# Counting the experts' rows in half tiles, with a shared first tile split over the two column halves of TensorE

## The edit

An expert's rows are counted in units of 64. Where the experts before it end on an odd number of halves, the expert's first tile begins with the preceding expert's last half tile (its first 64 rows), and holds 64 rows of its own. The last expert is rounded up so that the sum fills whole tiles. The first tile of experts 1 to 7 is always computed as two matmuls of 64 columns of the stationary operand each, one in each column half of TensorE. The lower one takes its weights at an address from a register (`parity`), the preceding expert's or the expert's own; the weight buffers of even and odd experts are now one buffer `W`, whose second half holds attention's buffers before. The tile that spans two experts is loaded in two halves, and the scales and shares of its rows are blended by two masks. The plan on VectorE is a prefix sum in three steps in place of eight, followed later by the row numbers ("places"). In the attention part, the four scatters of a batch are spread over GpSimd's next phase instead of issued together, and the loads of x and ctx stand earlier in SyncE's phase.

```diff
+        self.W = sb("W", [128, 2, 3, 2, 4096], F16)
+        self.wh = {(p, m): self.W[:, p, m] for p in range(2) for m in range(3)}
...
+    def both(parity, e, out, rows, w, wp, cols, start, stop):
+
+        if parity is None:
+            return pe.matmul(out, rows, m.wh[(e % 2, w)][:, wp, cols], start=start, stop=stop)
+        pe.matmul(out[0:64, :], rows[:, 0:64], m.W[:, bass.ds(parity, 1), w, wp, cols], start=start, stop=stop,
+                  tile_position=(0, 0), skip_group_check=True)
+        return pe.matmul(out[64:128, :], rows[:, 64:128], m.wh[(e % 2, w)][:, wp, cols], start=start, stop=stop,
+                         tile_position=(0, 64), skip_group_check=True)
...
         if e is not None:
+            parity = steps.parity if mark == "first" else None
...
-                        last = pe.matmul(m.psum[:, 2 * j + w, :], m.xT[:, 4 * xp + k, :], m.wh[(e % 2, w)][:, wp, c:c + 512],
-                                         start=(k == 0 and xp == 0 and wp == 0), stop=(k == 3 and xp == 1))
+                        last = both(parity, e, m.psum[:, 2 * j + w, :], m.xT[:, 4 * xp + k, :], w, wp, slice(c, c + 512),
+                                    start=(k == 0 and xp == 0 and wp == 0), stop=(k == 3 and xp == 1))
...
         if e2 is not None:
+            parity = steps.parity if mark == "second" else None
...
-    def load_rows(rows, to):
-        sp.dma_start_transpose(out=to, in_=m.Xs[rows, :].bitcast(F16)[:, 0:1024]).then_inc(S["rows_in"], 16)
-        sp.dma_start(m.xm[:, :], m.Xs[rows, 512:ROW]).then_inc(S["rows_in"], 16)
+    def load_rows(rows, to, part=slice(0, 128)):
+        sp.dma_start_transpose(out=to[:, :, part], in_=m.Xs[rows, :].bitcast(F16)[:, 0:1024]).then_inc(S["rows_in"], 16)
+        sp.dma_start(m.xm[part, :], m.Xs[rows, 512:ROW]).then_inc(S["rows_in"], 16)
...
+                if mark == "first" and e and j == 0:
+                    act.wait_ge(S["mixed"], e)
+                undo = m.i1[:, :] if mark == "first" and e else m.i0[:, e % 2:e % 2 + 1]
+                act.activation(m.sg[:, j, :], m.psum[:, 2 * j, :], ACT.Silu, scale=undo).then_inc(S["silu"], 1)
+                if j == (mark == "first") and mark in ("first", "second", "last") and e + 1 < NE:
                     row_sums(act, m, S, e + 1, ("first", "second", "last").index(mark))
...
-    chain(dve.tensor_scalar(NI[:, :], NI[:, :], 7, None, ALU.arith_shift_right))
...
-    for e in range(8):
-        chain(dve.tensor_tensor(CF[:, 9 + e:10 + e], CF[:, 8 + e:9 + e], CF[:, e:e + 1], ALU.add))
...
+    chain(dve.tensor_scalar(NI[:, 0:8], NI[:, 0:8], 6, None, ALU.arith_shift_right))
+    chain(dve.tensor_copy(NF[:, 0:8], NI[:, 0:8]))
+    chain(dve.tensor_scalar(m.sums[:, 0, 8:16], NF[:, 0:8], 2.0 * LEAST, None, ALU.max))
+    for i in range(3):
+        chain(dve.tensor_tensor(m.sums[:, i + 1, 8:16], m.sums[:, i, 8:16], m.sums[:, i, 8 - 2 ** i:16 - 2 ** i], ALU.add))
...
+        if spread:
+            scatter(done, 0, 0)
...
+        if ph % 2 and ph <= 7:
+            load_x(sp, m, S, io, (ph + 7) // 2)
+        if ph % 2 == 0 and ph <= 8:
+            load_ctx(sp, m, S, io, (ph + 6) // 2)
         if a < NH:
             swap(1, a)
```

More of the change, by code:

```diff
@@ L121, in __init__ @@
         self.tri, self.ones = sb("tri", [128, 128], F16), sb("ones", [128, 128], F16)
-        self.io8, self.eb = sb("io8", [128, 8]), sb("eb", [128, 8])
+        self.io8, self.route = sb("io8", [128, 8]), sb("route", [128, 33])
+        self.eb, self.up, self.even, self.turned, self.half = *(self.route[:, 8 * i:8 * i + 8] for i in range(4)), self.route[:, 32:33]
         self.OH, self.V, self.RK = sb("OH", [128, 16, 2, 8]), sb("V", [128, 16, 8]), sb("RK", [128, 16, 8])
@@ L125, in __init__ @@
         self.POS = sb("POS", [128, 16, 2], U32)
-        self.CI, self.CF = sb("CI", [128, 33], I32), sb("CF", [128, 25])
-        self.NI, self.NF = sb("NI", [128, 8], I32), sb("NF", [128, 8])
+        self.CI, self.CF = sb("CI", [128, 57], I32), sb("CF", [128, 25])
+        self.NI, self.NF = sb("NI", [128, 9], I32), sb("NF", [128, 9])
+        self.sums, self.oddI, self.odd = sb("sums", [128, 4, 16]), sb("oddI", [128, 8], I32), sb("odd", [128, 8])
+        self.pairs = sb("pairs", [128, 9], I32)
+        self.mine, self.other = sb("mine", [128, 8]), sb("other", [128, 8])
         v = self.wh[(0, 1)][:, :, :].rearrange("p a n -> p (a n)").bitcast(F32).rearrange("p (a b t n) -> p a b t n", a=2, b=2, t=2)
@@ L141, in attention, with part @@
         sb = self.sb
[L142 to L145, removed]
+        flat, used = self.W[:, 1].rearrange("p m a n -> p (m a n)").bitcast(F32), 0
+        def part(words):
+            nonlocal used
+            used += words
+            return flat[:, used - words:used]
+        self.X2 = part(2048).rearrange("p (b i n) -> p b i n", b=2, i=2)
+        self.xTr = part(1024).rearrange("p (i n) -> p i n", i=2)
+        rows = part(4 * ROW)
+        self.Xr = rows.rearrange("p (b i n) -> p b i n", b=2, i=2)
+        self.Xh = rows.bitcast(F16).rearrange("p (b i n) -> p b i n", b=2, i=2)
         self.wt, self.dd, self.tg2, self.cw = sb("wt", [128, 2, 2]), sb("dd", [128, 2]), sb("tg2", [128, 1]), sb("cw", [128, 2, 2, 8])
@@ L152, in attention @@
         self.PM, self.POSF = sb("PM", [128, 2, 2, 8]), sb("POSF", [128, 2, 2])
-        self.wT = sb("wT", [128, 3, 2, 256])
-        self.fT, self.sgn = sb("fT", [128, 2, 512]), sb("sgn", [128, 1])
+        self.wT = part(1536).rearrange("p (w t n) -> p w t n", w=3, t=2)
+        self.fT, self.sgn = part(1024).rearrange("p (w n) -> p w n", w=2), sb("sgn", [128, 1])
         self.bq, self.bv, self.bm, self.gx = sb("bq", [128, 2, 2]), sb("bv", [128, 2]), sb("bm", [128, 2]), sb("gx", [128, 1])
@@ L166, in attention @@
         self.q12 = v[:, 4096:6144].rearrange("p (w j n) -> p w j n", w=2, j=2)
-        self.vT = sb("vT", [128, 2, 4, 16, 32])
+        self.vT = part(4096).rearrange("p (b c h d) -> p b c h d", b=2, c=4, h=16)
         self.MX, self.m12 = sb("MX", [128, 2, 32]), sb("m12", [128, 2, 16], F16)
@@ L175, in experts @@
         sb = self.sb
-        for m in range(3):
-            self.wh[(1, m)] = sb(f"wh1{m}", [128, 2, 4096], F16)
         self.xm, self.xg, self.xT = sb("xm", [128, ROW - 512]), sb("xg", [128, 8, 128], F16), sb("xT", [128, 8, 128], F16)
@@ L510, in scalar_attention @@
         load(dst, nm, "small")
-    for dst, nm in ((m.gw, "gw"), (m.gf, "gf"), (m.tri, "tri"), (m.ones, "ones"), (m.io8, "io8"), (m.eb, "eb"), (m.tok, "tok")):
+    for dst, nm in ((m.gw, "gw"), (m.gf, "gf"), (m.tri, "tri"), (m.ones, "ones"), (m.io8, "io8"), (m.route, "route"), (m.tok, "tok")):
         load(dst, nm, "router")
@@ L801, in places @@
         dve.wait_ge(S["placed"], b)
-        step(dve.tensor_tensor(m.PF[:, :, :], m.RK[:, v, :], m.eb[:, :].rearrange("p (o e) -> p o e", o=1).to_broadcast([128, 2, 8]), ALU.add))
+        step(dve.tensor_tensor(m.PF[:, :, :], m.RK[:, v, :], m.eb.rearrange("p (o e) -> p o e", o=1).to_broadcast([128, 2, 8]), ALU.add))
         step(dve.tensor_tensor(m.PM[:, :, :, :], m.OH[:, v], m.PF[:, :, :].rearrange("p i (o e) -> p i o e", o=1).to_broadcast([128, 2, 2, 8]), ALU.mult))
@@ L990, in places @@
         PM = m.PM
-        step(pool.tensor_tensor(m.PF[:, :, :], m.RK[:, v, :], m.eb[:, :].rearrange("p (o e) -> p o e", o=1).to_broadcast([128, 2, 8]), ALU.add))
+        step(pool.tensor_tensor(m.PF[:, :, :], m.RK[:, v, :], m.eb.rearrange("p (o e) -> p o e", o=1).to_broadcast([128, 2, 8]), ALU.add))
         step(pool.tensor_tensor(PM[:, :, :, :], m.OH[:, v], m.PF[:, :, :].rearrange("p i (o e) -> p i o e", o=1).to_broadcast([128, 2, 2, 8]), ALU.mult))
@@ L1005, in scatter @@
         pool.wait_ge(S["shared_out"], b + 1)
[L1006 to L1009, removed]
+        pool.indirect_dma_start(out=m.Xs[:, :], out_offset=bass.IndirectOffsetOnAxis(ap=m.POS[:, 2 * b + i, k:k + 1], axis=0),
+                                in_=m.Xr[:, b % 2, i, :], in_offset=None).then_inc(S[f"scatter{b % 2}"], 16)
     for ph in range(FIRST, LAST + 1):
-        b = (ph + 4) // 2
+        b, done = (ph + 4) // 2, (ph - 4) // 2
+        spread = ph % 2 == 0 and 0 <= done < NB - 1
+        if spread:
+            scatter(done, 0, 0)
         if ph % 2 == 0 and 2 <= b < NB:
@@ L1023, in pool_attention @@
                 add_bias(i)
+        if spread:
+            scatter(done, 0, 1)
         for w in range(2):
@@ L1026, in pool_attention @@
                 rope_steps(pool, step, m, S, w, ph + 3)
+            if spread:
+                scatter(done, 1, w)
         if ph in (13, 15):
@@ L1036, in pool_attention @@
                 places((ph - 3) // 2)
-            scatter((ph - 3) // 2)
+    for i in range(2):
+        for k in range(2):
+            scatter(NB - 1, i, k)
 def sync_attention(sp, m, S, io, out):
@@ L1192, in __init__ @@
         self.second = self.first + 1 if e else 0
+        self.rows, self.next_rows, self.parity = e * REG + 64, None, None
+        if engine == ENG.SP:
```

(108 more changed lines are left out.)

12 lines of the change are left out of this document (3 added, 9 removed).

## The computation

```python
x = x + tanh(g_xattn[0]) * xattn(layernorm(x), ctx, ctx, ...)      # x: (8, 256, 512), 16 heads
x = x + tanh(g_ffn[0])   * ffn(layernorm(x), gate_w, w0, w1, wo)

def _routed_moe(x, gate_w, w0, w1, wo):          # x: (2048, 512), E = 8, K = 2, M = 1024
    top_logits, top_idx = jax.lax.top_k(jnp.einsum('td,de->te', x, gate_w), K)
    top_w = jax.nn.softmax(top_logits, axis=-1)
    cw = zeros((T, E)).at[arange(T)[:, None], top_idx].add(top_w)
    for e in range(E):
        h = jax.nn.silu(x @ w0[e]) * (x @ w1[e])
        out = out + cw[:, e:e + 1] * (h @ wo[e])
    return out
```

## The kernel as it stood

| | before |
|---|---|
| time, median of 3 | 1182.08 us (1179.32 to 1187.63) |
| profiled execution, its own time | 1178.01 us |
| its span | 1176.1 us |
| PE busy | 1097.8 us (93%) |
| DVE busy | 803.6 us (68%) |
| ACT busy | 686.2 us (58%) |
| share of PE in the chain that ended last | 74% |
| mean granted clock | 0.973 |

### One profiled run, no edit

The page is one execution under the profiler, slowest core; times in us unless marked ns, Lnnn a source line. Parts: engine busy times, 40 slices in busy tenths (PEclk is TensorE's granted clock), DMA queues, the critical chain, the costliest instruction groups (busy, mean ns, idle before and its releaser), DMA issues.

```text
span 1176.1 us, 17619 instructions
## 1 busy us (share of the span) xinstructions
PE 1097.8 (93%) x5498; PEld 443.1 (38%) x5498; DVE 803.6 (68%) x1585; ACT 686.2 (58%) x937; POOL 383.8 (33%) x492
## 2 busy tenths in 40 slices
PE   4698999999999999889889999999999999999996
PEld 1222333333333333233334444444444444444442
DVE  7768888988989888886565565755556563654531
ACT  2267777777777777787634474655446472653421
POOL 3572747757584847121310111111101111111101
PEclk8779999999999999899989999999999999999998
DMA  6325637243343223112466586767557674864433
GB/s 205 112 66 185 180 103 219 76 136 85 100 150 96 99 69 109 46 39 90 180 232 140 135 202 141 177 141 193 143 134 203 143 207 78 186 173 68 71 54 53
DMA packets 191382, 153.49 MB, mean 131 GB/s; under 512 B 131136, under 2 KB 152384, under 8 KB 191296
## 3 DMA queue, kind: packets, MB, share of 16 engines
q1 hardware_dynamic: 180640, 131.74, 40.1%
q0 software_dynamic: 7744, 18.09, 8.7%
q10 hardware_dynamic: 2912, 2.60, 0.7%
HBM read 73.67 MB, written 41.75 MB: 98 GB/s over the span
## 4 chain that ended last, share of the span: by engine, by line
PE 74%; DVE 12%; ACT 7%; issue 4%; DMA 2%; POOL 0%; SPq 0%; DVEq 0%; POOLq 0%; ACTq 0%
PE psum L1225 31%; PE psum L1235 16%; PE psum L337 6%; PE psum L324 6%; DVE MX L684 5%; PE psum L221 5%; ACT wh L497 4%; PE psum L312 3%; PE psum L264 3%; PE psum L231 2%; PE psum L246 1%; ACT wh L447 1%; PE psum L282 1%; PE psum L252 1%; ACT wh L562 1%
## 5 line engine op out<-in xcount | busy, mean ns | idle before, releaser
L1225 PE MATMUL psum<-wh,xT 128*128 128x512 f16 x1728 | 380.3, 380 | 4.8 <-DVE xT L1307 2.6
L497 ACT ACTIVATE wh<-psum,es 128x512 f32<-128x512 f32 x512 | 322.0, 689 | 73.3 <-PE psum L324 71.6
L684 DVE TENSOR_REDUCE MX<-psum 128x2 f32<-128x1024 f32 x256 | 309.8, 1218 | 59.6 <-PE psum L312 57.9
L1225 PEld LDWEIGHTS psum<-wh,xT 128*128 128x128 f16 x1728 | 169.3, 98 | 210.3 <-issue 7.6
L1235 PE MATMUL psum<-wh,hT 128*128 128x512 f16 x864 | 194.1, 381 | 3.5 <-DMA hT<-hn 3.5
L1390 POOL DMA_INDIRECT out<-yb,target x36 | 56.4, 1568 | 338.9 <-ACT yb L1266 325.9
L324 PE MATMUL psum<-stg 50*128 50x512 f16 x512 | 145.8, 394 | 18.9 <-ACT wh L497 15.7
L1339 DVE TENSOR_TENSOR hh<-sg,psum 128x512 f32<-128x512 f32 x72 | 49.3, 685 | 155.9 <-ACT sg L1256 155.9
L337 PE MATMUL psum<-wh,vT 128*32 128x512 f32 x1024 | 139.6, 618 | 0.0
L562 ACT ACTIVATE wh<-stg,scw 128x1024 f16<-128x1024 f32 x96 | 102.6, 1137 | 46.7 <-DVE c L614 31.5
L312 PE MATMUL psum<-stg 48*128 48x512 f16 x512 | 117.9, 390 | 10.3 <-DMA stg<-scr 6.4
(11 more groups left out here) (201 smaller groups left out, 1058.0 us busy)
## 6 DMA issues: line engine op xcount, KB each, us to landing
stg<-in_w SPq DMA_DIRECT2D x16, 2048.0 KB, 10.3
stg<-in_wo SPq DMA_DIRECT2D x8, 2048.0 KB, 10.7
stg<-scr SPq DMA_DIRECT2D x186, 64.0 KB, 3.9
Xs<-zero SPq DMA_DIRECT2D x40, 264.0 KB, 2.9
wh<-wh SPq DMA_DIRECT2D x64, 128.0 KB, 2.0
scr<-wh SPq DMA_DIRECT2D x32, 256.0 KB, 2.5
xs<-in_x SPq DMA_DIRECT2D x8, 512.0 KB, 5.0
out<-xs SPq DMA_DIRECT2D x8, 512.0 KB, 3.1
```

The source lines that it names most:

```text
L497: act.activation(m.Pb[:, c % 2, hh, :], m.psT[tile % 2], ACT.Exp, scale=m.es[:, hb // 2:hb // 2 + 1]).then_inc(S["exped"], 1)
L684: dve.tensor_reduce(m.MX[:, hb % 2, c0:c0 + 9:8], m.psS[tile % 2], AX_X, ALU.max, negate=True).then_inc(S["maxed"], 1)
L1225: last = pe.matmul(m.psum[:, 2 * j + w, :], m.xT[:, 4 * xp + k, :], m.wh[(e % 2, w)][:, wp, c:c + 512], start=(k == 0 and xp == 0 and wp = ...
```

## Expected

The prediction took TensorE to set the pace in the experts' part. From 1182 us it took 31 for tiles, added 12 for pairs and 3 for registers, loads and blends, and took 1 for the plan: 1165 us, range 1146 to 1200.

## Measured

New time over old: 0.9736, so faster.

| | before | after |
|---|---|---|
| time, median | 1184.86 us (4 runs, 1179.32 to 1188.10) | 1154.20 us (4 runs, 1150.34 to 1156.34) |
| ratio, with its 95% interval | | 0.9736 (0.970 to 0.977) |
| profiled execution, its own time | 1178.01 us | 1156.34 us |
| its span | 1176.1 us | 1154.5 us |
| PE busy | 1097.8 us | 1077.9 us |

What follows compares the result with a forecast made beforehand.

Steps and rivals of the forecast that it cites:

- TensorE sets the pace: Experts' part: TensorE is busy with 36 tiles, idling some 8 us; a tile that disappears saves its whole 15.55 us.
- Two tiles fewer: Experts' part: shared tiles bring 36 tiles to 34, saving 31 us; one (15.5 us) or three (47 us) possible.
- A pair of half matmuls: First tiles of seven experts: 504 pairs at 0.24 us, 0.024 over a whole matmul, adding 12 us.
- The strongest way to the other side: Experts' pairs: issue becomes the limit; without overlap 504 pairs add 109 us, about 1260 us; slower by over 1%: 0.22.
- Registers, half loads and blends: Experts' part: registers, two more row loads and blends add perhaps 3 us, mostly with a tile's time of slack.
- The moved scatters and loads: Attention part: moving the scatters and loads changes the time by zero, within 3 us.
- The shorter plan: Plan of the experts' rows: being shorter, it gives 1 us back.

## Afterwards

### Why the prediction was right in direction and 14 us short of the gain

The prediction was 1165 us from 1182, a gain of 17 us. Measured were 1154.2 us in place of 1184.9, a gain of 30.7 us.

- **TensorE sets the pace, so a tile that vanishes is worth its whole time: right.** This is the main cause of the outcome. The results are written 34 times, not 36. With every expert rounded up to whole tiles again, and all else as changed, TensorE did exactly 2 x 72 whole matmuls more and the kernel took 1184.3 us, against 1151.9 us with shared tiles: 32.4 us, where two times the 15.55 us that a tile takes on the chain of waits is 31.1 us. (Both kernels, and the other variants told of below, assert at run time that the plan's values lie within their bounds; with that the changed kernel took 1151.9 us.)
- **Two tiles fewer: right, in part by luck.** The rows of each expert were not known. It was worked out from padding that falls by 32 rows an expert on average, and data with one or three tiles less would have been as compatible with it, 15.5 us to either side.
- **A pair of half matmuls costs 0.24 us, 12 us in all: wrong, the term that failed.** The estimate read 0.11 us of issue out of the column quarters in attention, as though issue were the limit. Those rows don't show that: eight quarters take 1.06 us and four whole float32 matmuls 1.98 us, so four quarters take about what one whole matmul takes. Measured were 0.2196 us a pair against 0.2193 us for a whole matmul (busy 73.8 us for 336 and 284.2 us for 1296). The two matmuls of a pair start at the same 666.60 us. What does cost is the change between whole matmuls and pairs, 0.11 us each: with whole matmuls in place of all pairs the stretch from the second tile's `wo` product to the last tile's took 497.27 us in the trace against 500.45, 3.2 us for 28 changes. The times of these two kernels, 1151.1 and 1151.9 us, are too coarse to show it. The Trainium skill, TensorE: Matmul & The Clock Gate, section "Why this matters for your kernels" (the rows on small-K and small-M matmuls), says that matmuls in distinct column groups run concurrently; by that a pair takes about one matmul's time, and the trace agrees with 0.22 us a pair.
- **The strongest way to the other side, 109 us if the halves don't overlap: a real price, not paid here.** With both matmuls of each pair in the same half of the array the kernel took 1264.3 us in its one run, 112.4 us more. What keeps the pair free is the placement, not that a half matmul is short: each half lasts 0.38 us in the records, as a whole one does, and takes the same 0.216 us of the array. The arithmetic for the address in TensorE's queue, the other half of that argument, showed in no time.
- **Registers, half loads and blends, 3 us: not far off, though not hidden by slack.** The order of the attention part alone gave 1179.9 us, and with the pairs, registers, loads and blends on top of it at 36 tiles 1184.3 us: 4.4 us, or 2.8 us by the ratios to the kernel before. Of this the changes between whole matmuls and pairs take 3.2 us in the traces, so the times leave about 1 us for the rest; the traces show 2.0 us of it, at the second tile. The prediction let a tile's time of slack hide most of these steps, but the rows of the second tile came later, and TensorE was waiting for them (4.37 us in place of 3.31, in the changed kernel with asserts against the order alone). Behind the longer wait its 48 matmuls took 13.07 us in place of 12.00, at a granted clock of 0.50 (1.2 GHz) in the 5 us around their start.
- **The moved scatters and loads, zero within 3 us: wrong.** In the kernel before, the new order alone gave 1179.9 us against 1186.3, ratio 0.9961 (0.994 to 0.9982). With the old order put back into the changed kernel it took 1162.4 us against 1151.9. By these two comparisons the order is worth 5 to 10 us. About 5 us of the larger one are seen: with the old order in the changed kernel TensorE waited for ScalarE's exponentials for 9.9 us between 190 and 480 us of the trace, against 4.4 us with the new order, most of the excess in five waits, each within 3 us behind four scatters issued together. In the kernel before, the same scatters bring no such wait (4.4 us with the old order, 4.6 us with the new), so what the order gives there stays open, and so does why ScalarE is late. TensorE was busy for 434.6 us between 100 and 560 us of the trace with the new order and for 425.6 us with the old one in the changed kernel, but for 431.5 and 431.1 us in the kernel before, and at granted clocks between 0.97 and 0.99. The start of the experts' part in single traces (600.6 us in the profiled run before, 606.7 us in that after) scatters as much as the effect. The place of the five waits points to the scatters and not to the loads, but neither was moved alone.
- **The shorter plan, 1 us: 0.3 us in the trace.** On VectorE the serial sum took 1.52 us for its eight additions and takes 0.57 us for three, but other steps of the plan grew: from its first instruction to the end of its last it took 3.86 us and takes 3.58 us. No run isolated it.

So the sum came out at 17 us of gain where 30.7 us were measured. The pairs cost 3 us and not 12, the registers, loads and blends 1 to 2 us and not 3, and the attention part, put at zero, gave some 5 to 6 us. Put together these make about 32 us of gain. The changed kernel showed 30.7 us, and the same kernel with asserted bounds 34.9 us beside other runs of the kernel before. The two comparisons are no closer than that, so the smaller parts can't be told apart in the times to better than about 4 us. The price of the tiles comes from kernels that ran beside each other, and that of the pairs from the traces.

### What to carry to other kernels

Where TensorE sets the pace and groups of rows are padded to whole tiles, let two groups share a tile: two matmuls of 64 columns of the stationary operand, one in each column half of the array, take the time of one of 128, even with the weights' address in a register. Keep such pairs together, as each change between them and whole matmuls took about 0.1 us. The saving is the number of tiles that vanish times a tile's time on the chain of waits, so count the tiles, not the rows. A price for such pairs is read from the distance between the starts of neighbouring matmuls in the trace, not from how many instructions there are; and a change that also moves transfers elsewhere needs a run for that move alone.

### What the runs showed of the hardware that was not expected

Loading the stationary operand doesn't get cheaper with fewer columns: 98 ns for 128 x 128 and 110 ns for 128 x 64 (median). Two such loads and two matmuls in 0.216 us still left the pairs at the pace of whole matmuls. At the change from pairs to whole matmuls the step was 0.32 us in place of 0.216, and the change from whole matmuls to pairs took as much again; the 28 changes of the experts' part came to 3.2 us. The Trainium skill, TensorEngine Tiling (Array Packing), section "Key Properties", says that a change of the tiling mode drains TensorE; the trace agrees, with 0.11 us a change. Behind four scatters issued together TensorE waited 0.8 to 1.6 us for ScalarE in the changed kernel with the old order, and not in the kernel before, whose buffers lie elsewhere; the reason is open.
